# A decoder layer on one core: output projection and feed-forward prelude joined into one stage

### Which function is being tuned?

```python
# cross-attention, end
attn = _fq_unsigned(softmax(q @ k.T), axis=-1)      # step = max/255, at least 1e-8
out = einsum('bhqk,bhkd->bhqd', attn, v)            # v on integer steps, one step per column
x = x + out.reshape(B, N, C) @ Wp + bp
# feed-forward, start
z = (x - mean) / sqrt(var + 1e-5)
logits = z @ gate_w.T                               # softmax, best 2 of 8 experts
sh = silu(z @ sw1.T) * (z @ sw2.T) @ sw3.T          # shared expert, 704 wide
x = x + y_experts + sh
```

### What does the change do?

`cross_output` and `feed_forward` become one block. GpSimd scales tiles 0 to 6 during the scores, each when it is finished, and tile 7 at the start of the new block; the factors come from a power of -1 in place of VectorE's reciprocal. GpSimd also adds the bias to the residual during the scores, and the first three chunks of feed-forward weights are loaded there. In the new block tile n is transposed, tile n-1 projected, summed and measured, and tile n-3 of z transposed and split, in one loop; z is computed by GpSimd instead of VectorE. The first half of the hidden layer is issued ahead of the transposes of z for the last two tiles, and the gate is computed in two halves. The load of the first routed expert waits for the last transpose of o.

```diff
 # cross_scores, sync
+            sp.wait_ge(wlo_ok, 1)
+            for c in range(RAW):
+                sp.dma_start(ff_raw[:, c, :], ff_dram[c, :, :]).then_inc(ff_in[c], 16)
 # cross_scores, gpsimd
+            for t in range(TT):
+                nc.gpsimd.tensor_tensor(x_res[:, t, :], x_res[:, t, :], bias_p[:, :], ALU.add).then_inc(xb_ok, 1)
+            for s in used_before:
+                nc.gpsimd.sem_clear(range(s, s + 1))
+            for t in range(TT - 1):
+                pool.wait_ge(act_tile, 2 * t + 2)
+                pool.wait_ge(out_read, t + 1)
+                scale_output(nc, pool, t, scaled, 5 * t, o_raw, z_sum, p_step, v_step, minus_one)
+
+def scale_output(nc, pool, t, chain, done, o_raw, z_sum, p_step, v_step, minus_one):
+    o = o_raw[:, t, :]
+    heads = o.rearrange("p (h d) -> p h d", h=H)
+    nc.gpsimd.tensor_tensor(p_step[:, t, :], z_sum[:, t, :, 0], z_sum[:, t, :, 1], ALU.add).then_inc(chain, 1)
+    pool.wait_ge(chain, done + 1)
+    nc.gpsimd.tensor_tensor(p_step[:, t, :], p_step[:, t, :], minus_one[:, :], ALU.pow).then_inc(chain, 1)
+    pool.wait_ge(chain, done + 2)
+    nc.gpsimd.tensor_scalar(p_step[:, t, :], p_step[:, t, :], Q_FLOOR, 0.0, ALU.max, ALU.add).then_inc(chain, 1)
+    pool.wait_ge(chain, done + 3)
+    nc.gpsimd.tensor_tensor(heads, heads, p_step[:, t, :].unsqueeze(2).broadcast_to([P, H, D]), ALU.mult).then_inc(chain, 1)
+    pool.wait_ge(chain, done + 4)
+    nc.gpsimd.tensor_tensor(o, o, v_step[:, :], ALU.mult).then_inc(chain, 1)
 # the joined block, sync
-            chunk(0)
...
-            chunk(1)
-            chunk(2)
+            sp.wait_ge(oT_ok, TT)
             for e in range(LATE):
                 expert(e)
 # scalar
-            for t in range(TT):
+            for n in range(TT + 1):
+                if n < TT:
+                    high_o(n)
+                if n >= 3:
+                    high_z(n - 3)
+                if n == 1:
                     split_up(0)
...
+                if n == 3:
+                    split_up(1)
+            high_z(TT - 2)
+            high_z(TT - 1)
             hidden(0)
 # gpsimd
+            scale_output(nc, pool, TT - 1, o_ok, 0, o_raw, z_sum, p_step, v_step, minus_one)
             split_up(0)
+            for t in range(TT):
+                pool.wait_ge(ve_ok, t + 1)
+                nc.gpsimd.tensor_tensor(rstd[:, t:t + 1], ve[:, t:t + 1], minus_half[:, 0:1], ALU.pow).then_inc(rstd_ok, 1)
+                pool.wait_ge(rstd_ok, t + 1)
+                nc.gpsimd.tensor_scalar(z[:, t, :], x_res[:, t, :], mv[:, t, 0:1], rstd[:, t:t + 1],
+                                        ALU.subtract, ALU.mult).then_inc(z_ok, 1)
 # vector
+            for n in range(TT + 1):
+                if n < TT:
+                    low_o(n)
+                if n >= 1:
+                    residual(n - 1)
+                if n >= 3:
+                    low_z(n - 3)
...
+            low_z(TT - 2)
+            low_z(TT - 1)
             hidden(0, 0)
 # tensor
+            for n in range(TT + 1):
+                if n < TT:
+                    turn_o(n)
+                if n >= 1:
+                    project(n - 1)
+                if n >= 3:
+                    turn_z(n - 3)
             hidden(0, 0)
+            turn_z(TT - 2)
+            turn_z(TT - 1)
+            gate(0)
             hidden(0, 1)
-            gate()
+            gate(1)
             hidden(1, 0)
```

More of the change, by code:

```diff
@@ L53, in constants @@
     minus_half = sb("minus_half", [P, 2 * H], F32)
+    minus_one = sb("minus_one", [P, H], F32)
     made = ctx.enter_context(nc.semaphore("const_made"))
@@ L58, in _ @@
             nc.gpsimd.memset(minus_half[:, :], -0.5)
+            nc.gpsimd.memset(minus_one[:, :], -1.0)
             nc.gpsimd.memset(ident[:, :], 0.0).then_inc(made, 1)
@@ L71, in _ @@
             pool.wait_ge(made, 6)
-    return x_res, (ident, mask, minus_half, ident16, ident_bf)
+    return x_res, (ident, mask, minus_half, minus_one, ident16, ident_bf)
 Z_TURNS = [("z", 0), ("z", 1), ("z", 2), ("q", 0), ("k", 0), ("z", 3), ("q", 1), ("k", 1), ("z", 4), ("q", 2), ("k", 2),
@@ L1191, with cross_scores @@
 HKT = KT // 2
-def cross_scores(nc, k_parts, v_raw, v_rstep, v_int, q_int, q_step, q_nstep, o_raw, z_sum, wp_dram, bp_dram, wp, ident16):
+def cross_scores(nc, k_parts, v_raw, v_rstep, v_int, q_int, q_step, q_nstep, o_raw, z_sum, wp_dram, bp_dram, wp, ident16,
+                 p_int, pT, p_step, v_step, minus_one, x_res, used_before, ff_dram, ff_raw, ff_in):
     with ExitStack() as ctx:
@@ L1213, in sem @@
             return ctx.enter_context(nc.semaphore("cs_" + name))
-        p_int = sb("cs_p_int", [P, 2, KEYS], I16)
-        pT = sb("cs_pT", [P, 2, KT, P], I16)
         top = sb("cs_top", [P, 2, 3], F32)
@@ L1250, in cross_scores @@
         wlo_ok = sem("wlo_ok")
+        xb_ok = sem("xb_ok")
+        scaled = sem("scaled")
         block = ctx.enter_context(nc.Block(no_gpsimd_drain=True))
@@ L1293, in _ @@
             nc.gpsimd.tensor_tensor(w_lo[:, :, :], w_raw, w_hi[:, :, :].bitcast(F32), ALU.subtract).then_inc(wlo_ok, 1)
+            for t in range(TT):
[6 more added lines that the diff above has]
+                scale_output(nc, pool, t, scaled, 5 * t, o_raw, z_sum, p_step, v_step, minus_one)
+            pool.wait_ge(scaled, 5 * (TT - 1))
+            pool.wait_ge(xb_ok, TT)
             pool.wait_ge(wlo_ok, 1)
@@ L1419, in _ @@
             units(pe, step)
[L1422 to L1545, removed]
@@ L1548, in cross_attention @@
-def cross_attention(nc, wq, bq, ctxT, raw0, raw0_in, wkv_in, bkv, wp, bp, v_raw, x_res, mv, rstd, ident, minus_half, ident16,
-                    ident_bf, used):
+def cross_attention(nc, wq, bq, ctxT, raw0, raw0_in, wkv_in, bkv, wp, bp, v_raw, x_res, mv, rstd, ident, minus_half,
+                    minus_one, ident16, ident_bf, used, ff_dram, ff_raw, ff_in):
     with ExitStack() as ctx:
@@ L1573, in cross_attention @@
         w_raw = v_raw[:, TT:TT + CK, :]
+        p_int = sb("cs_p_int", [P, 2, KEYS], I16)
+        pT = sb("cs_pT", [P, 2, KT, P], I16)
+        sb("cs_gap", [P, 2 * P], F32)
         w_hi = sb("wp_hi", [P, CK, C], F32R)
@@ L1577, in cross_attention @@
         z_sum = sb("z_sum", [P, TT, H, 2], F32)
+        p_step = sb("p_step", [P, TT, H], F32)
         cross_scores(nc, k_parts, v_raw, v_rstep, v_int, q_int, q_step, q_nstep, o_raw, z_sum, wp, bp,
-                     (w_raw, w_hi, w_lo, bias), ident16)
-        cross_output(nc, x_res, mv, rstd, o_raw, z_sum, v_step, w_hi, w_lo, bias, ident, minus_half, used)
+                     (w_raw, w_hi, w_lo, bias), ident16, p_int, pT, p_step, v_step, minus_one, x_res, used,
+                     ff_dram, ff_raw, ff_in)
+        return o_raw, z_sum, p_step, v_step, w_hi, w_lo
+def scale_output(nc, pool, t, chain, done, o_raw, z_sum, p_step, v_step, minus_one):
[10 more added lines that the diff above has]
+    nc.gpsimd.tensor_tensor(o, o, v_step[:, :], ALU.mult).then_inc(chain, 1)
 E_N, I_W = 8, 352
@@ L1600, in run_rows, with output_and_experts @@
     return dram[u * P:(u + 1) * P, :]
-def feed_forward(nc, gate_dram, rank_dram, starts_dram, w_dram, experts_dram, slots_dram, y_dram, out_dram, x_res, mv,
-                 rstd, ident, mask):
+def output_and_experts(nc, gate_dram, rank_dram, starts_dram, w_dram, experts_dram, slots_dram, y_dram, out_dram, x_res, mv,
+                       rstd, ident, mask, minus_half, minus_one, late, raw_1, w_in):
+    o_raw, z_sum, p_step, v_step, wp_hi, wp_lo = late
     with ExitStack() as ctx:
@@ L1618, in first @@
                 return first_room.enter_context(nc.sbuf_tensor(name, shape, dt))
-            first("ff_first_experts", [P, LATE, EXPERT_W], F32)
-            raw_1 = first("ff_raw_1", [P, RAW, 3 * C], F32)
+            first("ff_first_room", [P, LATE, EXPERT_W], F32)
+            first("ff_raw_room", [P, RAW, 3 * C], F32)
             z = first("ff_z", [P, TT, C], F32)
@@ L1625, in feed_forward @@
             first("ff_gap_1", [P, 3 * EXPERT_W - RAW * 3 * C - TT * C - 8 * C], F32)
+            with nc.sbuf_tensor("co_o_hi", [P, 2, CK, P], F32R) as o_hi, nc.sbuf_tensor("co_o_lo", [P, 2, CK, P], F32R) as o_lo, \
+                    nc.sbuf_tensor("co_stats", [P, 2, 6], F32) as stats, nc.sbuf_tensor("co_ve", [P, TT], F32) as ve:
+                pass
             dn_hi_1 = first("ff_dn_hi_1", [P, FIRST, C], F32R)
@@ L1713, in feed_forward @@
         tz = py
+        to = pc
+        po = h1
         pl = pc[0][:, 0:TT * E_N].rearrange("p (t e) -> p t e", t=TT)
@@ L1736, in feed_forward @@
         dve = sem("dve")
-        w_in = [sem(f"w_in{i}") for i in range(RAW)]
+        o_ok = sem("o_ok")
+        oT_ok = sem("oT_ok")
+        ohi_ok = sem("ohi_ok")
+        olo_ok = sem("olo_ok")
+        po_ok = sem("po_ok")
+        sum_ok = sem("sum_ok")
+        stats_ok = sem("stats_ok")
+        mv_ok = sem("mv_ok")
+        ve_ok = sem("ve_ok")
+        rstd_ok = sem("rstd_ok")
```

(128 more changed lines are left out.)

### What did one profiled run look like?

How to read it: one execution, slowest core, us unless ns; L and a number is a source line. 1 busy time by engine, 2 the same in 40 slices (tenths; PEclk the granted TensorE clock), 3 DMA queues, 4 the chain that set the end, 5 groups by cost and what they waited for, 6 DMA issues and landing times. The chain is left out here.

```text
span 1198.3 us, 21781 instructions
## 1 busy us (share of the span) xinstructions
PE 978.5 (82%) x8049; PEld 667.7 (56%) x8049; DVE 834.3 (70%) x1398; ACT 646.0 (54%) x1040; POOL 271.8 (23%) x265
## 2 busy tenths in 40 slices
PE   4988987999877677767777767675889899999996
PEld 3744835888654444444444444444667666556665
DVE  6858656899888999999999999997634321111225
ACT  3453362455677888888888888885133012121220
POOL 1135054566407700000000000002524500000032
PEclk9999999999987999999999999998979899999998
DMA  8400002110000100000000000000040792221134
GB/s 315 167 1 1 1 1 105 55 36 19 8 1 1 46 1 1 0 0 0 0 0 0 0 0 0 0 0 1 24 157 2 292 404 89 83 102 62 62 93 145
DMA packets 24858, 68.19 MB, mean 57 GB/s; under 512 B 2722, under 2 KB 6818, under 8 KB 23778
## 3 DMA queue, kind: packets, MB, share of 16 engines
q1 hardware_dynamic: 20114, 52.48, 11.7%
q0 software_dynamic: 4400, 14.42, 3.7%
q10 hardware_dynamic: 288, 0.52, 0.2%
HBM read 49.07 MB, written 18.35 MB: 56 GB/s over the span
## 5 line engine op out<-in xcount | busy, mean ns | idle before, releaser
L1317 ACT ACTIVATE cs_p_int<-cs_s_b,cs_bias,cs_step_now 128x1024 int16<-128x1024 f32 x128 | 154.0, 1203 | 63.8 <-DVE cs_bias L1352 63.8
L1345 DVE TENSOR_REDUCE cs_top<-cs_s_b 128x1 f32<-128x512 f32 x256 | 164.7, 685 | 12.3 <-PE cs_s_b L1374 3.4
L1374 PE MATMUL cs_s_b<-k_parts,q_int 96*128 96x512 bf16 x256 | 80.0, 395 | 110.5 <-ACT cs_p_int L1317 110.4
L1382 PE MATMUL cs_tp<-ident,cs_p_int 128*128 128x128 f16 x2048 | 159.4, 222 | 2.9 <-ACT cs_pT L1323 1.1
L1333 DVE TENSOR_REDUCE cs_top<-cs_s_a 128x1 f32<-128x1024 f32 x128 | 155.5, 1215 | 4.3 <-PE cs_s_a L1374 4.3
L1317 ACT ACTIVATE cs_p_int<-cs_s_a,cs_bias,cs_step_now 128x1024 int16<-128x1024 f32 x128 | 152.8, 1194 | 0.0
L1382 PEld LDWEIGHTS cs_tp<-ident,cs_p_int 128*128 128x128 f16 x2048 | 121.6, 98 | 48.5 <-issue 44.7
L2198 PE MATMUL ff_h<-ff_experts,ff_zgT 128*128 x368 | 112.9, 460 | 0.9 <-ACT ff_zgT L1837 0.9
L1480 POOL TENSOR_TENSOR co_o<-co_o,v_step 128x512 f32<-128x512 f32 x8 | 10.6, 1330 | 414.3 <-DVE co_o L1502 414.3
L1374 PE MATMUL cs_s_a<-k_parts,q_int 96*128 96x512 bf16 x256 | 80.3, 396 | 22.7 <-ACT cs_p_int L1317 17.9
L1360 DVE COPY cs_pT<-cs_tp 128x1024 int16<-128x1024 int16 x128 | 87.1, 680 | 3.3 <-PE cs_tp L1382 3.1
(11 more groups left out here) (287 smaller groups left out, 2120.7 us busy)
## 6 DMA issues: line engine op xcount, KB each, us to landing
ff_experts<-in_experts_dram SPq DMA_DIRECT2D x8, 2176.0 KB, 14.1
slots<-sa_zero SPq DMA_DIRECT2D x1, 5888.0 KB, 24.9
ff_zg<-slots POOLq DMA_DIRECT2D x23, 256.0 KB, 2.9
run_y<-ff_yv SPq DMA_DIRECT2D x23, 256.0 KB, 2.0
ff_raw<-in_weights_dram SPq DMA_DIRECT2D x6, 768.0 KB, 5.2
ck_raw<-in_ctxT_dram SPq DMA_DIRECT2D x8, 512.0 KB, 3.2
stage<-in_cwkv_dram SPq DMA_DIRECT2D x2, 1024.0 KB, 5.1
out_dram<-x_res SPq DMA_DIRECT2D x8, 256.0 KB, 2.0
```

The lines of the kernel that those rows point to most:

```text
L1317: nc.scalar.activation(p_int[:, u, half * HALF:(half + 1) * HALF], s[:, :], ACT.Exp, bias=bias[:, u:u + 1], scale=step_now[:, h:h + 1], ac ...
L1345: nc.vector.tensor_reduce(top[:, u, 1 + c:2 + c], s_b[:, c * 512:(c + 1) * 512], AX_X, ALU.max).then_inc(max_ok, 1)
L1374: ins = nc.tensor.matmul(s[:, c * 512:(c + 1) * 512], q_int[0:3 * D, t, h, :], k_parts[0:3 * D, h, keys:keys + 512], start=True, stop=True)
L1382: ins = nc.tensor.transpose(tp[:, k, :], p_int[:, u, key:key + P].bitcast(F16), ident16[:, :])
```

### What were the times without the change?

| what | us |
|---|---|
| median of 3 runs | 1199.49 |
| the profiled execution, its own time | 1200.02 |
| its span in the trace | 1198.3 |
| PE (TensorE matmul) busy | 978.5 (82%) |
| DVE (VectorE) busy | 834.3 (70%) |
| ACT (ScalarE) busy | 646.0 (54%) |
| POOL (GpSimd) busy | 271.8 (23%) |
| DVE busy of the 120 us from 300 to 420 and from 660 to 780, in the scores | 106.42 and 114.35 |
| POOL busy in the same two stretches | 62.83 and 0.00 |

### What happened to the run time?

Change in run time: -1.6%.

The changed kernel takes 1177.22 us, the median of 4 runs (1175.26 to 1178.96), beside 1198.29 us for the kernel before in the same comparison. The ratio is 0.9839, with a 95% interval of 0.9815 to 0.9863: 16 to 22 us less. The profiled execution took 1178.96 us, its span is 1177.2 us.

A forecast was written before the change was run, and what follows sets the result against it. Where the change acts, a serial handover, not an engine, was taken as the limit. The terms -4 - 17.4 + 2.9 - 1.6 gave -20.1 us, less about 0.6 us for warm-up: 1180 us, range 1173 to 1187.

The forecast's parts named there:

- The handover after the scores loses 4 us: Scores' end: tile 0 is scaled long before, TensorE begins about 3.6 us earlier, no GpSimd wait at tile 1; 4 us off.
- a warm-up: About 0.6 us for a warm-up that remains, taken off the summed gain of 20.1 us.
- The gap of 17.4 us shrinks to a tile's transposes, and eight transposes at 0.36 us come back: Last projection to first hidden matmul: 17.4 us shrinks to one tile's transposes; eight z transposes on TensorE cost 2.9 us.
- Hidden matmuls no longer at low clock, 1.6 us: Start of the shared hidden layer: the first eight matmuls, before at the low clock, gain some 1.6 us.
- VectorE has 3.1 us of work for a tile against 3.6 us of TensorE and just keeps up: Joined loop: VectorE's work of about 3.1 us a tile stays close to but under TensorE's 3.6 us.
- a risk: Pipeline stalls on GpSimd's normalisation, 5 us more; with scaling holding up VectorE in the scores, about 1205 us; slower 0.04.
- The work moved into the scores costs nothing there: Scores: GpSimd's 1.34 us passes cost nothing; it is otherwise idle, and VectorE's copies kept 0.68 us with GpSimd half busy.
- After the hidden layer's start TensorE goes on without a gap, so the gain shifts everything behind it: After 878 us: TensorE runs on without a gap, so the gain should shift everything behind it.

### Why was the prediction right, and where a step missed?

The prediction was 1180 us with a range of 1173 to 1187; the kernel takes 1177.22 us beside 1198.29 before. The main cause of the gain is the overlap: the normalisation, the transposes and the splits of z now run beside the projection, and the 17.4 us between the last matmul of the projection and the first of the hidden layer, in which TensorE had mostly waited and had transposed z at a low clock, shrank to 0.6 us. With the two halves put one after the other in the otherwise changed kernel, it took 1190.23 us in a second series of runs, where the kernel before took 1195.95: by the ratios (0.9942 beside 0.9839) 12 us more, in the trace 15.1 us more up to the routing, and the gap was back at 17.37 us. About 2 of the 15.1 us are a collision of VectorE with GpSimd that the changed kernel doesn't have. The second cause is the scaling done during the scores, about 5 us: with it put back behind the scores the same stretch of the trace took 5.0 us more. The kernel took 1179.75 us, 5.65 us over a kernel of the same series that keeps the scaling in the scores (and loads the weights late); by the ratios to the kernel before (0.9862 beside 0.9839) it is 2.8 us, with intervals that overlap.

Step by step:

- *The handover after the scores loses 4 us.* It lost 3.5: from the scores' end to the end of the first projection it is 8.3 us (832.17 to 840.43) where it was 11.8 us. Transposes begin 4.2 us earlier (3.6 were forecast) and the first projection 4.9 us earlier, but the clock stays at 0.50 for that whole projection, whose matmuls stand 0.43 us apart instead of 0.23: 1.4 us are lost again. In the kernel before, seven of the twelve ran at the full clock. The prediction had left 0.6 us for a warm-up, so 3.4 us in all. So the sum of this step came out by luck: two errors of 0.8 and 0.9 us cancel. In two further kernels with the same scaling the stretch took 7.6 and 7.8 us instead of 8.3, so this term differs by some 0.7 us between profiled executions.
- *The gap of 17.4 us shrinks to a tile's transposes, and eight transposes at 0.36 us come back.* Right in kind. Each takes 0.35 to 0.44 us; six of the eight lie ahead of the hidden layer, 2.5 us, and two within it, 0.80 us, so 3.3 us where 2.9 were forecast. From the scores' end to the first hidden matmul: 50.93 to 32.53 us.
- *Hidden matmuls no longer at low clock, 1.6 us.* The stretch from the first hidden matmul to the routing's matmuls is 0.66 us shorter, with the 0.80 us of transposes in it: 1.5 us gained at the clock.
- *VectorE has 3.1 us of work for a tile against 3.6 us of TensorE and just keeps up.* Right: it waits 0.60 us for TensorE in a turn. GpSimd, whose normalisation the prediction named as a risk but did not add up for the loop, is nearly as close to its limit: 2.08 us for the normalisation, 0.56 us for the power, and 0.88 us of waiting. When it was given one pass of 1.3 us more a tile, TensorE went from 3.61 us a tile to 3.95 us or more for three tiles.
- *The work moved into the scores costs nothing there.* No cost is shown. The scores took 468.9 us in the changed kernel, 467.9 and 467.3 us in two other kernels that scale there, and 467.3, 467.3 and 467.1 us in three that do not. Tile by tile it is clearer: a tile of the scores took 57.49 us in a kernel that scales beside it and 57.48 us in one that doesn't, and the tiles of the changed kernel that took up to 58.17 us lie in stretches with a granted clock of 0.94 to 0.97, where the other two had 1.00. The prediction had inferred this from 120 us of the kernel before, from 300 to 420 us, in which GpSimd was half busy. The scores begin only at 360 us; in the 60 us that belong to them GpSimd was busy for 45.6 us, so the inference stood on firmer ground than it said. VectorE's copies took the same time, 681 ns in the mean both for the 24 that overlap work of GpSimd in the changed kernel and for the other 104. The group of the copies, from the page of the changed kernel (680 ns each before):

```profile
L1376 DVE COPY cs_pT<-cs_tp 128x1024 int16<-128x1024 int16 x128 | 87.1, 681 | 3.2 <-PE cs_tp L1398 3.1
```

The copies read PSUM. Where VectorE multiplies two tiles of SBUF beside GpSimd it is otherwise: in the kernel before, the multiplication by head took 1.79 us over a GpSimd pass, and 0.66 us alone:

```profile
834.47 1.26 POOL L1481 TENSOR_TENSOR x_res<-x_res,bias_p 128x512 f32<-128x512 f32 x1
...
834.49 1.79 DVE L1502 TENSOR_TENSOR co_o<-stage,co_p_step 128x512 f32<-128x512 f32 x1
...
842.54 0.66 DVE L1502 TENSOR_TENSOR co_o<-stage,co_p_step 128x512 f32<-128x512 f32 x1
```

The Trainium skill, page "SBUF — State Buffer", section "Who interferes with whom", says that only a port pair shared by VectorE and GpSimd contends: a VectorE instruction with two SBUF inputs contends with a GpSimd instruction that reads SBUF, and one in a 2-port mode contends too, while one with at most one SBUF input outside these modes does not. By that, this trace agrees in both places.

- *After the hidden layer's start TensorE goes on without a gap, so the gain shifts everything behind it.* This step missed as it was put, though its conclusion held. TensorE pauses there: in the changed kernel 3.7 us for the first rows of the routed tokens and 2.4 us ahead of the last sums, in the kernel before 3.4 us for a sum of VectorE and 6.2 us ahead of the last sums. From the routing to the end five of six profiled executions agree within 1 us (270.0 to 271.0), whatever their stage was; the one of the kernel before has 277.2. Whoever subtracts the two spans alone would book 6.7 us there as a gain, and the 4.6 us by which the changed kernel's scores ended late as a loss. The first is no gain of the change: the kernel before with only the early weight load added has the same code there and takes 270.2 us. Of the second, 3.1 us lie ahead of the scores, a stretch that took from 359.0 to 363.3 us in the six, and 1.6 us in the scores, where no cost of the change is shown.

The stage gives 18.40 + 0.66 = 19.1 us; the sum of the prediction was 19.5. The medians give 21.1 us and the ratio 19.3 us, with an interval from 16 to 22 us, so the stage accounts for the measured gain within its uncertainty.

The early load of the weights, which is part of the change, brings nothing. Taken back, the kernel took 1174.1 us, a ratio of 0.9804 (0.9766 to 0.9842) to the kernel before and no slower than with it; added alone to the kernel before, it gave 1195.42 us, a ratio of 0.9994 (0.9976 to 1.0013). In the kernel before the first split of the weights was over at 877.35 us, just before the last transposes of z at 877.69 us; in the changed one the load has some 30 us to land.

### What carries over to other kernels?

Between two stages that each run over tiles, look for the stretch in which the bounding engine idles at a low clock, and count it from its last instruction of the one stage to its first of the other; if the second stage needs only single tiles of the first, this is what an overlap can give back, less the second stage's own instructions. Then count each helping engine's work for one turn of the joined loop against that of the bounding engine: here 0.3 us too much on GpSimd slowed each of the three tiles that it reached. Before a difference far from the change is explained, look at the same stretch in a third trace.

### What did the runs show of the hardware?

- A power on GpSimd costs by the column: 2.93 us for 128x16 values, 1.66 us for 128x8, 0.56 us for 128x1. In the scores it is hidden. At the start of the joined block the last tile's 2.93 us are hidden too, as that tile is needed last.
- GpSimd's normalisation of 128x512 with two operands by partition (subtract, then multiply) took 2.08 us. With constants in place of those operands a pass over 128x512 took 0.62 us, and one with two operands by partition that multiplies and then adds 0.77 us in the median (0.82 us in the mean). So the operands by partition are not what makes it slow; whether the subtraction or the order of the two operations does was not tried.
- A GpSimd pass can hold up a VectorE pass with a single tensor of SBUF as input as well: with the two halves one after the other, a normalisation of 128x512 on VectorE took 2.55 us beside a GpSimd pass that ended at 864.80 us, and 0.54 us alone.
- The low clock (1.2 GHz) after the pause at the scores' end lasts through 8 transposes and 12 matmuls, from 832.57 to about 840 us. TensorE was busy for 7.32 of the 9 us from 831 us on.
